# Expert tiles shared between parts of the tokens, and a last stage in three parts instead of two

**Profiler page.** One profiled execution on the slowest core, in us unless ns is written; L12 is line 12 of the kernel. 1 busy time (PEld: TensorE's weight loads), 2 busy tenths in 40 slices (PEclk: granted clock), 3 DMA queues, 4 the chain that ended last, 5 costly groups with the idle time before them and its releaser, 6 DMA issues. The chain is left out here.

```text
span 1277.0 us, 31999 instructions
## 1 busy us (share of the span) xinstructions
PE 1135.2 (89%) x11702; PEld 959.3 (75%) x11702; DVE 830.1 (65%) x1800; ACT 652.2 (51%) x1171; POOL 611.2 (48%) x627
## 2 busy tenths in 40 slices
PE   6979997999999999399999999987899878999930
PEld 4766666689999877288888888875577778999930
DVE  6868997743222343378888888884689675666742
ACT  5417774425566542166665665653687503566610
POOL 4761325126567474733334444333254326566775
PEclk9999999899999999699999999998999888999975
DMA  7001213202233321100000000000110331233332
GB/s 193 10 2 49 54 49 136 102 17 65 71 77 82 98 71 32 39 2 1 0 0 0 1 0 0 0 1 6 21 19 17 113 109 44 68 79 78 87 108 64
DMA packets 61908, 62.64 MB, mean 49 GB/s; under 512 B 12592, under 2 KB 50864, under 8 KB 61296
## 3 DMA queue, kind: packets, MB, share of 16 engines
q1 hardware_dynamic: 51824, 42.52, 11.2%
q0 software_dynamic: 9088, 18.63, 6.3%
q10 hardware_dynamic: 896, 0.17, 0.1%
HBM read 42.67 MB, written 16.52 MB: 46 GB/s over the span
## 5 line engine op out<-in xcount | busy, mean ns | idle before, releaser
L1623 POOL DMA_INDIRECT f_xn<-f_xn_rows,f_source x156 | 149.0, 955 | 49.4 <-issue 48.2
L1977 PE MATMUL f_bank<-f_xT,f_w_tile 128*128 128x128 f32 x1248 | 167.5, 278 | 0.0
L1988 PE MATMUL f_bank<-f_w_down,f_hidden 128*128 x1248 | 165.1, 276 | 0.0
L1977 PEld LDWEIGHTS f_bank<-f_xT,f_w_tile 128*128 128x128 f32 x1248 | 154.4, 195 | 0.0
L1988 PEld LDWEIGHTS f_bank<-f_w_down,f_hidden 128*128 128x128 f32 x1248 | 152.5, 193 | 0.0
L1634 POOL DMA_INDIRECT f_hot_row<-f_slots_y,f_slots x128 | 123.7, 966 | 38.3 <-issue 38.0
L1050 POOL TENSOR_TENSOR ret_rstd<-ret_var,ret_minus_half 128x8 f32<-128x8 f32 x32 | 52.7, 1647 | 173.8 <-DVE ret_var L1089 173.8
L1879 ACT ACTIVATE f_w_tile<-f_w_up 128x512 f32 x156 | 96.3, 620 | 30.1 <-DVE f_owner L1778 28.3
L885 PEld LDWEIGHTS a_mixed_psum<-a_v_diag,a_probT 128*64 128x64 f32 x2048 | 66.6, 139 | 59.9 <-ACT a_probT L837 43.7
L747 POOL TENSOR_TENSOR X<-X,a_mixed 128x128 f32<-128x128 f32 x64 | 29.2, 456 | 159.2 <-DVE a_mixed L780 155.8
L788 DVE TENSOR_REDUCE a_top<-a_scores 128x16 f32<-128x1024 f32 x64 | 78.3, 1224 | 36.0 <-PE a_scores L870 34.8
(11 more groups left out here) (284 smaller groups left out, 2788.1 us busy)
## 6 DMA issues: line engine op xcount, KB each, us to landing
f_slots_y<-f_y_out SPq DMA_DIRECT2D x76, 128.0 KB, 2.0
a_v_rows<-in_ctx SPq DMA_DIRECT2D x16, 256.0 KB, 4.0
f_xn_rows<-f_xn SPq DMA_DIRECT2D x16, 256.0 KB
f_w_up<-in_f_up SPq DMA_DIRECT2D x1, 2560.0 KB, 10.2
f_w_down<-in_f_down SPq DMA_DIRECT2D x1, 2560.0 KB, 17.7
f_xn<-f_xn_rows,f_source POOLq DMA_INDIRECT x156, 2.6
X<-in_x SPq DMA_DIRECT2D x4, 512.0 KB, 7.6
kv_ctxT<-in_ctxT SPq DMA_DIRECT2D x8, 256.0 KB, 5.9
```

The costliest lines, as they stand in the source:

```text
L1623: pool.indirect_dma_start(out=x_in[:, s % RING, :], out_offset=None, in_=xn_rows[:, :], in_offset=bass.IndirectOffsetOnAxis(ap=source[:, s ...
L1977: last = pe.matmul(bank_h[m % 3][:, j * P:(j + 1) * P], w_tile[m % W_RING][:, j * P:(j + 1) * P], xT[m % 3][:], start=True, stop=True)
L1988: last = pe.matmul(bank_y[m % 2][:, 0:D].unsqueeze(1), hidden[m % 3][:, j, :], w_down[:, bass.ds(expert + E0, 1), j, :], start=(j == 0), s ...
```

**Old kernel.**

| what | us |
|---|---|
| time, median of three | 1282.48 |
| the profiled execution: its own time | 1278.75 |
| the profiled execution: its span | 1277.0 |
| TensorE busy in the span | 1135.2 (89%) |
| VectorE busy | 830.1 (65%) |
| ScalarE busy | 652.2 (51%) |
| GpSimd busy | 611.2 (48%) |
| L1623, 156 fetches: busy, idle before them | 149.0, 49.4 |
| L1634, 128 returns: busy, idle before them | 123.7, 38.3 |

**Computes.**

```python
gate_scores = jax.nn.softmax(x @ Wg + bg, axis=-1)
topk_scores, topk_idx = jax.lax.top_k(gate_scores, TOP_K)
...
for e in range(NUM_EXPERTS):
    h = jax.nn.gelu(x @ W1[e] + b1[e])
    y = h @ W2[e] + b2[e]
    output = output + y * combine_w[..., e:e + 1]
```

**Modification.** The parts of the tokens share the expert tiles: each expert has one run of slots over all tokens, cut at tile borders into segments. A part fills the tiles that it opens, and the next part goes on in a tile that was left partly full. So there are 71 expert tiles instead of 78, in each of the two stages. The slot of a token depends on the part (a limit and a shift for each part and expert), which takes more steps of VectorE in the routing. The source list is collected in two halves whose columns overlap, and the overlap is added. The owner of each tile is found for all tiles at once, with one matmul. `f1` has three parts of 16, 8 and 8 token tiles, four groups of the list ahead of the loop and four in it, three buffers for the returns, fetches 8 to 28 tiles ahead of the transposes (8 to 21 before), and four groups of returns added in the loop, at tiles 52, 57, 62 and 68. `f0` keeps its two parts.

```diff
--- before.py
+++ after.py
-    parts, E, PM = len(part_tiles), E0 + EXPERTS, max(part_tiles)
-    V = parts * EXPERTS
-    counts = [slot_tiles(t) for t in part_tiles]
-    M, NM = sum(counts), max(counts)
-    start = [sum(counts[:part]) for part in range(parts + 1)]
+    parts, E = len(part_tiles), E0 + EXPERTS
+    M, SEGMENTS = slot_tiles(TILES), parts + 1
+    early = (TOP_K * part_tiles[0] * P - EXPERTS * (P - 1) + P - 1) // P
+    whole = [TOP_K * sum(part_tiles[:part + 1]) + EXPERTS for part in range(parts - 1)] + [M]
+    columns = [(0, whole[0]), (early, M)]
+    NM = max(end - begin for begin, end in columns)
     first_tile = [sum(part_tiles[:part]) for part in range(parts + 1)]
     first_group = [t // GTILES for t in first_tile]
-    part_of = [part for part in range(parts) for _ in range(counts[part])]
+    part_of = [part for part in range(parts) for _ in range(part_tiles[part] // GTILES)]
+    front, HOT_LATER = first_group[1], spec["hot_later"]
+    AHEAD_FIRST, AHEAD_MORE = spec["ahead"]
     RING = TILES
-    BY_POOL, ADDED_AT = range(first_group[1]) if spec["last"] else (), spec["added_at"]
-    lots = [(start[part] + begin, size) for part in range(parts)
-            for begin, size in in_lots(counts[part], (1, 1, 2, 4) if part == 0 else (4,))]
+    BY_POOL, ADDED_AT = range(front) if spec["last"] else (), spec["added_at"]
+    lots = in_lots(M, (1, 1, 2, 4))
     lot_of = {begin: n for n, (begin, _) in enumerate(lots)}
-    stores = [(part, begin, size) for part in range(parts) for begin, size in in_lots(counts[part], (STORED,))]
-    store_of = {start[part] + begin + t: n for n, (part, begin, size) in enumerate(stores) for t in range(size)}
-    stores_of = [sum(1 for part, _, _ in stores if part < upto) for upto in range(parts + 1)]
+    stores = in_lots(M, (STORED,))
+    store_of = [n for n, (_, size) in enumerate(stores) for _ in range(size)]
+    stores_for = [1 + store_of[tiles - 1] for tiles in whole]
...
-        slots_y = [nc.dram_tensor(f"{name}_slots_y{part}", (counts[part] * P, D), F32,
-                                  kind="Internal").ap() for part in range(parts)]
-
-        by_token, by_expert = [P, TILES, EXPERTS], [P, V, PM]
+        slots_y = nc.dram_tensor(f"{name}_slots_y", (M * P, D), F32, kind="Internal").ap()
+
+        by_token, by_expert = [P, TILES, EXPERTS], [P, EXPERTS, TILES]
...
+        row_sets = hot_row + [sb(f"rows{k}", [P, TOP_K, GTILES, P]) for k in range(spec["more_rows"])]
+        rows = [h[:].rearrange("p n t d -> p t n d") for h in row_sets]
...
-                for n, (part, begin, size) in enumerate(stores):
-                    sp.wait_ge(S["y_ready"], start[part] + begin + size)
-                    sp.dma_start(slots_y[part].rearrange("(j p) d -> p j d", p=P)[:, begin:begin + size, :],
+                for n, (begin, size) in enumerate(stores):
+                    sp.wait_ge(S["y_ready"], begin + size)
+                    sp.dma_start(slots_y.rearrange("(j p) d -> p j d", p=P)[:, begin:begin + size, :],
...
-                    waits = [(S["source_ready"], part_of[begin] + 1), (S["xT_in_psum"], begin + size - AHEAD_FIRST - AHEAD_MORE * begin // M)]
+                    waits = [(S["source_ready"], 1 if begin + size <= early else 2), (S["xT_in_psum"], begin + size - AHEAD_FIRST - AHEAD_MORE * begin // M)]
...
-                    part = max(p for p in range(parts) if first_group[p] <= m)
+                    part = part_of[m]
                     if m in first_group:
-                        stores_done(pool, stores_of[part + 1])
-                    turn(pool, (added[1], GTILES * (m - 1)), (S["hot_used"], GROUPS))
+                        stores_done(pool, stores_for[part])
+                    turn(pool, (added[1], GTILES * (m - len(rows) + 1)), (S["hot_used"], GROUPS))
                     for t in range(GTILES):
                         for n in range(TOP_K):
                             tile = GTILES * m + t
                             pool.indirect_dma_start(
-                                out=rows[m % 2][:, t, n, :], out_offset=None, in_=slots_y[part][:, :],
+                                out=rows[m % len(rows)][:, t, n, :], out_offset=None, in_=slots_y[0:whole[part] * P, :],
...
+                seq(dve.tensor_tensor(count[:], running[:, :, part_tiles[0] - 1::part_tiles[1]],
+                                      before_it[:].unsqueeze(2).to_broadcast(per_count), ALU.subtract))
+                shape = [P, EXPERTS, parts, TILES]
+                seq(dve.tensor_tensor(over[:], count[:].unsqueeze(3).to_broadcast(shape),
+                                      tile_bounds[:].unsqueeze(1).to_broadcast(shape), ALU.is_gt))
+                seq(dve.tensor_reduce(full[:].rearrange("p k e -> p e k"), over[:], AXIS.X, ALU.add))
+                seq(dve.tensor_copy(until[:, 1::parts, :], full[:, 0::parts - 1, :]))
+                shape = [P, parts - 1, EXPERTS]
+                seq(dve.scalar_tensor_tensor(out=until[:, 2:parts + 1, :], in0=full[:, 0:parts - 1, :], scalar=1.0,
+                                             in1=full[:, parts - 1:parts, :].to_broadcast(shape),
+                                             op0=ALU.add, op1=ALU.min))
+                seq(dve.tensor_tensor(tiles[:], until[:, 1:, :], until[:, 0:SEGMENTS, :], ALU.subtract))
...
+                    at = slice(first_tile[part], first_tile[part + 1])
+                    shape = [P, part_tiles[part], EXPERTS]
+                    seq(dve.tensor_tensor(key[:, at, :], logit[:, at, :],
+                                          limit[:, part, :].unsqueeze(1).to_broadcast(shape), ALU.is_ge))
+                    seq(dve.tensor_tensor(key[:, at, :], key[:, at, :],
+                                          more[:, part, :].unsqueeze(1).to_broadcast(shape), ALU.mult))
+                    seq(dve.tensor_tensor(logit[:, at, :], logit[:, at, :],
+                                          first_shift[:, part, :].unsqueeze(1).to_broadcast(shape), ALU.add))
+                seq(dve.scalar_tensor_tensor(out=logit[:], in0=key[:], scalar=float(P), in1=logit[:],
+                                             op0=ALU.mult, op1=ALU.add))
...
+                def sources_first():
+
+                    dve.wait_ge(S["hot_used"], front)
+                    dve.tensor_copy(source[:, 0:early], bank_s[0][:, 0:early]).then_inc(S["source_ready"], 1)
+                    seq(dve.tensor_copy(mixed[:], bank_s[0][:, early:whole[0]]))
+
+                def sources_rest():
+
+                    dve.wait_ge(S["hot_used"], GROUPS)
+                    seq(dve.tensor_tensor(source[:, early:whole[0]], bank_s[1][:, 0:whole[0] - early], mixed[:], ALU.add))
+                    dve.tensor_copy(source[:, whole[0]:M], bank_s[1][:, whole[0] - early:M - early])\
...
-                for q in range(first_group[1]):
+                for q in range(front):
                     hot(q)
-                sources(0)
-                for part in range(parts):
-                    N = counts[part]
-                    shape, numbers = [1, N, EXPERTS], tile_numbers[0:1, 0:N].unsqueeze(2)
-                    seq(dve.tensor_tensor(ended[:, 0:N, :], tile_end[0:1, experts_of(part)].unsqueeze(1).to_broadcast(shape),
-                                          numbers.to_broadcast(shape), ALU.is_le))
-                    seq(dve.tensor_reduce(tile_owner[:, 0:N], ended[:, 0:N, :], AXIS.X, ALU.add))
-                    seq(dve.tensor_scalar(tile_owner[:, 0:N], tile_owner[:, 0:N], float(EXPERTS - 1), None, ALU.min))
-                    dve.tensor_copy(owner[:, start[part]:start[part + 1]], tile_owner[:, 0:N])\
-                        .then_inc(S["owner_ready"], 1)
-                    dve.wait_ge(S["owner_ready"], part + 1)
+                seq(dve.scalar_tensor_tensor(out=ended[:], in0=flat(tile_end), scalar=segment_table[:, 4 * EXPERTS:],
+                                             in1=segment_table[:, 0:SEGMENTS * EXPERTS], op0=ALU.is_le, op1=ALU.mult))
+                dve.tensor_reduce(tile_owner[:], ended[:], AXIS.X, ALU.add).then_inc(S["owner_column"], 1)
+                sources_first()
+                dve.wait_ge(S["owner_in_psum"], 1)
+                dve.tensor_scalar(owner[:], bank_o, float(EXPERTS - 1), None, ALU.min).then_inc(S["owner_ready"], 1)
...
-                    if parts > 1 and s in HOT_LATER:
-                        hot(first_group[1] + HOT_LATER.index(s))
-                        if s == HOT_LATER[-1]:
-                            sources(1)
-                    if parts > 1:
-                        for m, begin in enumerate(ADDED_AT):
-                            if s in range(begin, begin + 4):
-                                add_rows(dve, m, s - begin)
+                    if s in HOT_LATER:
+                        hot(front + HOT_LATER.index(s))
+                    if s == spec["listed"]:
+                        sources_rest()
+                    for m, begin in enumerate(ADDED_AT):
```

(103 more changed lines are left out.)

26 lines of the change are left out of this document (9 added, 17 removed).

**Predicted.** TensorE was taken to pace the first expert stage and GpSimd to bound the end of the last. The terms 13 + 25 - 2 = 36 us gave a forecast of 1246 us, between 1235 and 1262.

**After the run.** Change in run time: -1.6%.

The changed kernel took 1260.14 us (median of four, 1259.34 to 1260.72), against 1280.59 us for the kernel before in the same comparison. The ratio is 0.9843 with a 95% interval of 0.9821 to 0.9865: 20 us faster, where 36 had been forecast. Run once more on another chip it took 1260.42 us, ratio 0.986 (0.9839 to 0.9882).

What follows compares the result with a forecast made beforehand.

Steps and rivals of the forecast that it cites:

- the 36 us in the sum: Whole kernel: 13 us from the first expert stage plus 25 from the last, minus 2 for added VectorE steps.
- The first expert stage: seven tiles at 1.89 us, 13.2 us, all of it arrives: First expert stage: TensorE sets the pace, so seven tiles fewer take 13.2 us off, with nothing behind standing still.
- The last stage: GpSimd's last fetch leaves 25 us earlier, and the returns follow at the old pace: Last stage, bounded by GpSimd: fetches end near 1158 us, 25 us before the old 1184; returns keep their pace.
- A dozen dependent VectorE steps cost 2 us, net of the shorter first half of the list: Ahead of each loop: about a dozen more dependent VectorE steps, estimated 2 us after the shorter first half's saving.
- The list ready at about tile 17: Last stage's loop: the lot at tile 24 needs the whole source list, ready about tile 17, near 1096 us.
- the forecast's 1096 us: Last stage: time near which the whole source list is ready, from which 47 fetches at 1.3 us end near 1158.
- The rival: VectorE waits in the loop for returned groups: From tile 52 waits stall the loop and last groups, longer routing delays both stages: about 1290 us; slower 0.03.

**Why the prediction was right or wrong.**

The changed kernel is 1.6% faster, 1260.1 us for 1280.6; 1246 us had been forecast with a range of 1235 to 1262. The time lies 2 us inside the upper end, and the range held by its width: of the 36 us in the sum 17 did not arrive. The main cause of the gain is what was named. Each of the two expert stages runs 71 expert tiles instead of 78, and in the last stage GpSimd issues its last fetch earlier: first to last fetch 107.6 us for 126.5. The step that failed is the stretch ahead of the loop in the last stage: it was counted with about 2 us of extra routing, and the first fetch came 9.6 us later in its stage. In the traces 8.2 of these 9.6 us are TensorE's clock: the longer routing left TensorE idle for 5.2 us ahead of the list's matmuls, which build the list of source rows, its granted clock fell from 1.00 to 0.50, and they ran at half speed. A second miss is the date of the whole list inside the loop, 8.9 us counted from the first fetch; it was partly made up by the fetches and returns behind it.

- **The first expert stage: seven tiles at 1.89 us, 13.2 us, all of it arrives.** Right in mechanism and nearly in size. From the first fetch to the last statistics it lost 12.1 us; after the longer routing (1.9 us) some 10 us are left. VectorE waits 37.7 us there for TensorE's shared experts, as it did (37.2).
- **The last stage: GpSimd's last fetch leaves 25 us earlier, and the returns follow at the old pace.** The mechanism is right, the size is not: the stage became 10.7 us shorter. From the moment the second half of the list is ready GpSimd has no pause longer than 0.5 us: 47 fetches in 60 us (62 forecast), eight groups of returns at 10.2 us (10.45 forecast), and the end 19.9 us after the start of the last group (19.6). But that moment was forecast 66 us after the one-hot sum that opens the placement of the tokens, with 2 us of routing set aside, and it came 84.7 us after it. (From 1158 us, where the fetches were forecast to end, to the old 1184 it is 26 us; the sum took 25.)
- **A dozen dependent VectorE steps cost 2 us, net of the shorter first half of the list.** This is the step that failed. The steps cost 4.2 us (15.9 us for 11.7 from the one-hot sum to the first one-hot tile), and they had a second effect that was not in the sum: TensorE's idle transposes ahead of the list now ended 5.2 us and not 1.3 us before its matmuls, its granted clock went from 1.00 to 0.50, and a group's matmuls took 3.47 us for 1.88. In place of the 2.4 us that one group fewer should give back, the list took 5.7 us longer. Without the low clock the estimate was nearly right: with 36 more idle transposes, which bridged the gap, the first fetch came 1.4 us later in its stage than before (28.0 us after the one-hot sum for 26.7); with the 1.9 us of the first stage that is 3.3 us where 2 were counted.
- **What shows the clock as the cause.** With 36 more idle transposes in the changed kernel the clock stayed at 1.00 in the trace, and the stretch from the one-hot sum to the last additions to X was 7.5 us shorter (220.4 for 228.0). The times of that kernel alone do not show it: 1256.5 us, ratio 0.9825 (0.9797 to 0.9854), overlaps the changed kernel's 0.9843 (0.9821 to 0.9865). The clear measurement is the reverse one. In the kernel before, with 32 idle transposes fewer and nothing else changed, the clock was 0.50 through the list and the time rose by 9.7 us (ratio 1.0076, 1.0051 to 1.01). The Trainium skill, page "TensorE: Matmul & The Clock Gate", section "Part 1: The HAM clock gate", says that the default state is the throttled one and that activity releases it. These traces agree that the low level comes back with idle time: in the five with gaps of 3.7 to 5.4 us the list ran at 0.50, in one of them from within its first group.
- **The list ready at about tile 17.** It was in the forecast, but dated too early: from the first fetch to the whole list it took 48.4 us, where the forecast's 1096 us stands 39.5 us behind the first fetch of the kernel before. The seven tiles behind the tenth were priced at the loop's steady rate, 1.89 us each. Two groups of the list stand between them, and a tile with a group takes 4.6 us from its transpose to the next (1088.0 to 1092.6 us), so these seven tiles took 18.8 us (1084.2 to 1103.0 us) and not 13.2. It is no effect of the low clock: with the gap bridged the stretch from the first fetch to the whole list was 49.6 us. With the list complete at tile 13 and not 16 the same stretch was 44.3 us, the one from the one-hot sum to the last additions took 3.6 us less in the trace, and the time was 1253.0 us (ratio 0.9781, 0.975 to 0.9811).
- **Three parts against sharing alone.** With the last stage left in two parts the kernel took 1268.5 us, ratio 0.9915 (0.9888 to 0.9942). Sharing alone gave that stage 2.3 us at the low clock; the three parts, the longer lead and the third buffer together gave 8.8 us more, and were not tested one by one.
- **The rival: VectorE waits in the loop for returned groups.** It does wait in the last stage, 9.2 us in four waits, but the loop's end was not on the path. TensorE's last matmuls of the loop end at about 1216.4 us, the last store landed at 1218.3 us, and GpSimd reaches the group that needs it at 1227.6 us, without a pause before it.

In the traces the span fell by 19.3 us where 36 had been forecast. The missing 17 us are, by stretches: 1.9 in code that was not changed, ahead of the first stage; 1.1 in the first stage's loop and 1.9 in its routing, where the 2 us set aside for both stages pay for the latter; and 14 in the last stage (25 forecast, 10.7 measured). Those 14 are 9.6 up to the first fetch (8.2 by the clock, 1.4 by the longer steps), 8.9 from there to the whole list, less some 4.3 that fetches and returns took less than was assumed. With the gap bridged by 36 more idle transposes the kernel was expected at 1251.5 us and took 1256.5 us (1254.2 to 1259.4). Its four executions differ by 5 us, and only one of them was traced, so how often the low clock came back is not known.

**What to carry to other kernels.**

Work that keeps TensorE busy while another engine computes is sized for that engine's time. When a change makes the other engine's chain longer by 4 us, the filler has to grow with it, or the matmuls behind it can run at half the clock. Here that cost 8.2 us in the trace, twice what the longer chain itself cost; 36 more transposes were the whole edit, and in one of the two traces with them the clock stayed up. Price extra small steps on a serial stretch by what the next engine does with the gap, and not by their own duration alone. And where one engine issues a continuous stream to the end, as GpSimd's 142 us of fetches and returns after the list, date the moment at which that stream can start; everything behind it follows by counting.

**What the hardware showed that was not expected.**

- The low clock stays while TensorE is busy. In the changed kernel it was busy for 18.5 us of 18.5 in the list at a granted clock of 0.50, and in the kernel before with 32 idle transposes fewer for 22.3 us of 22.3. The same matmuls ran for 11 us at 1.00 in the kernel before, where the clock was up as they began. The idle transposes ahead of the list did raise it: in the changed kernel it was 0.50 between 1021 and 1024 us, as they began, and 1.00 between 1026 and 1034.3. The section of the Trainium skill named above has it that activity releases the throttle; that fits the transposes, but in the stretches of the list it did not happen, and the measurement decides.
- The clock can also fall with hardly a gap. After 1.43 us of idle time it fell behind the list's first group in the one trace of the kernel with both 36 more transposes and the earlier list; after 1.35 us (the transposes alone) and 1.28 us (the kernel before) it did not. The same section of the Trainium skill says that how long the slow phase lasts varies from run to run. That the fall itself varies is what these three traces show, and they do not show its reason.
- Code that was not changed differs by some us between executions: the stretch up to the one-hot sum of the first expert stage took 234.9 to 238.3 us, and that of the last stage came at 1016.0 us with its two parts and at 1021.2 us with its three, in kernels that are the same up to there. A difference of 4 us is read better from the changed stage in the trace than from five timed executions, as long as the clock in that trace is read with it.
